# The second gate's scores computed in the output projection, with split weights kept in memory

## What was changed

- The logits of the second gate are taken as a sum. For the part of attention, w_c gets eight more columns, Wc @ middle (middle is the centred gate weight), so that a product of the output projection has 264 columns and its last eight are scores. For the part of the residual, the value product of the attention projection gets eight columns with middle; the result times the row's standard deviation is kept as lx and added.
- The output stage and the second gate are one block. It adds, measures, routes once over all 32 tiles (the first gate's Route class), writes the normed rows and issues the first four gathers itself. There is no transposing of X any more.
- The first experts stage writes the split weights to DRAM (12.6 MB); 2.1 MB of them are read back during the heads, the other 10.5 MB in the new block. The second gate neither loads the plain weights nor splits them.
- The heads stage scales results by half batch (8 heads) and leaves only the last half batch to the new block.
- In the first gate GpSimd makes the low parts of all eight experts (before, VectorE made the last two after routing).
- The value products of the projection have a PSUM bank for each tile and are evicted by the tile.
- Y, the heads' K tiles, VP and the projection's buffers are placed in the weights' room.

```diff
 # the new block (second_gate), cut
+    den_in: den <- OD[last half batch];  raw <- OD;  gate_up(4), gate_up(5)
+    rec -> RD;  wide <- RD;  gate_up(6..15)
+    sp.wait_ge(yhi_done, NG // 2); sp.wait_ge(plo_done, CC * NG // 2)
+    down(0, 0..3);  store(0..3)
+    sp.wait_ge(yhi_done, NG); sp.wait_ge(dlo_done, NG - BY_POOL)
+    down(1, 0..3);  store(4..7)
+            @block.tensor
+                for g in range(NG):
+                    pe.wait_ge(plo_done, CC * (g + 1))     # dlo_done for g >= 6
+                    for u in range(2):
+                        if g >= 1:
+                            pe.wait_ge(x_done, 2 * (g - 1) + u + 1)
+                        for a in (2 * u, 2 * u + 1):
+                            m = three(pe, psW[:, a, 0:CE], y[0], y[1], w)
+                        m.then_inc(summed, 1)
+                route.ranks(pe, 0)
+                route.products(pe)
+            @block.gpsimd
+                for g in range(4):
+                    low(g)
+                pool.wait_ge(y_in, 32)
+                scaled(q, z) x 4
+                for g in range(4, BY_POOL):
+                    low(g)
+                pool.wait_ge(route.slots_done, 1)
+                (wait for all xn stores; the first four gathers)
+            @block.vector
+                route.prepare(dve, T_)
+                dve.wait_ge(den_in, 16)
+                dve.reciprocal(rec[:, :], den[:, :]).then_inc(rec_done, 1)
+                for g in range(5):
+                    add(g)
+                    measure(g)
+                invert(0); add(5); low(6); measure(5); low(7); add(6); measure(6); add(7)
+                route.choices(dve, T_, 0, lg[:, :, :])
+                measure(7)
+                route.begins(dve, T_)
+                route.place(dve, T_, 0)
+                invert(1)
+                route.open_gap(dve, T_, rstd[:, :])
+                route.shift(dve, T_)
+                route.low_places(dve, 0)
+                for i in range(route.CH):
+                    route.block_places(dve, i)
+                route.weights(dve, T_)
+                route.similar(dve, T_)
+                route.slots(dve, T_)
+                route.experts(dve, T_)
 # first experts stage, DMA queue
                         early.load(sp, h_done)
+                        for src, dst, width in ((wgu, w_d[0], CC * 2 * F), (wdn, w_d[1], 2 * CC * C)):
+                            for k in range(2):
+                                for at in range(0, dst.shape[2], width):
+                                    sp.wait_ge(h_done, 20 + 2 * n)
+                                    sp.dma_start(dst[k, :, at:at + width], src[k][:, at:at + width].bitcast(F32)
+                                                 ).then_inc(saved, 16)
 # first gate
-                high(5)
+                for e in range(5, E):
+                    high(e)
                 for i in range(route.CH):
                     route.partitions(act, i)
-                for e in range(BY_POOL, E):
-                    high(e)
 # projection
-                def value(g, u):
-                    for a in range(2):
-                        m = three(pe, psV[u][:, a, :], x[0], x[1], w)
-                    m.then_inc(v_made, 1)
+                def value(g, a):
+                    j, n = g % 2, PER * g + a
+                    if n >= 2:
+                        pe.wait_ge(v_out, 2 * (n - 1))
+                    w = [[w_eff[s][:, c, 3 * C:4 * C + E] for c in range(CC)] for s in range(2)]
+                    three(pe, psV[n % 2][:, 0:C + E], x[0], x[1], w).then_inc(v_made, 1)
+                def value_out(g, a):
+                    act.activation(VP[g // 2][...], psV[n % 2][:, 0:C]..., ACT.Copy).then_inc(v_out, 1)
+                    act.activation(lx[:, n, :], psV[n % 2][:, C:C + E], ACT.Copy, scale=std[:, g, a:a + 1]).then_inc(v_out, 1)
```

More of the change, by code:

```diff
@@ L512, in __init__ @@
         self.slot_i = sb("slot_i", [P, NB], I32)
-        self.psR = [ps(f"psR{j}", [P, 512]) for j in range(2)]
+        self.psR = [ps(f"psR{j}", [P, 512]) for j in range(self.NQ)]
         self.slots_ps = ps("slots_ps", [P, 2, NB])
         self.TOT, self.ONE = 256, 320
-        assert G * E <= self.TOT and self.ONE + NT // 2 * E <= 512 and self.NQ == 2
+        assert G * E <= self.TOT and self.ONE + NT // 2 * E <= 512
         self.sim_in, self.counted, self.ranked, self.gap_done, self.odds_done, self.slots_done = (
@@ L726, in part @@
             return spare[:, room[0] - width:room[0]]
-        xt_flat = [part(CC * W * P) for j in range(RT)]
-        xT = [a.rearrange("p (c n) -> p c n", c=CC) for a in xt_flat]
+        xt_flat = part(RT * CC * W * P)
+        xT = [xt_flat[:, j * CC * W * P:(j + 1) * CC * W * P].rearrange("p (c n) -> p c n", c=CC) for j in range(RT)]
         XA, XB = ([part(W * C).rearrange("p (t c) -> p t c", c=C) for j in range(n)] for n in (RA, RB))
-        lgT = [part(W * P)[0:E, :] for j in range(2)]
+        lg_flat = part(2 * W * P)
+        lgT = [lg_flat[0:E, j * W * P:(j + 1) * W * P] for j in range(2)]
         assert room[0] <= SPARE
-        gate_w, middle = sb("gate", [P, CC, E]), sb("middle", [P, CC, E])
+        gate_w = sb("gate", [P, CC, E])
         stats, mv = sb("stats", [P, NT, 6]), sb("mv", [P, NT, 2])
@@ L805, in _ @@
                 store(6)
+                weights(6)
                 store(3)
-                weights(6)
+                weights(7)
                 store(4)
-                weights(7)
                 store(5)
@@ L898, in _ @@
                 route.exponentials(act)
-                high(5)
+                for e in range(5, E):
+                    high(e)
                 for i in range(route.CH):
                     route.partitions(act, i)
-                for e in range(BY_POOL, E):
-                    high(e)
             @block.gpsimd
             def _(pool):
-                for e in range(BY_POOL):
+                for e in range(E):
                     for n, (h, l) in enumerate(parts(e)):
@@ L980, in _ @@
                     route.block_places(dve, i)
+                route.weights(dve, T)
                 route.similar(dve, T)
@@ L983, in _, with moe @@
                 route.experts(dve, T)
-                route.weights(dve, T)
-                for e in range(BY_POOL, E):
-                    for n, (h, l) in enumerate(parts(e)):
-                        dve.wait_ge(whi_done, 3 * e + n + 1)
-                        dve.tensor_tensor(l, l.bitcast(F32), h.bitcast(F32), ALU.subtract).then_inc(low_done, 1)
-def moe(nc, sh, name, X, weight, x_d, xt_d, out_d, gate_d, sim_d, gu_d, dn_d, xn_d, ys_d, wgu, wdn, consts, out_done, spare, early):
+def moe(nc, sh, name, gate, X, weight, out_d, xn_d, ys_d, wgu, wdn, consts, out_done, early, w_d):
     NT, E, C, F, CC, NB = sh.NT, sh.E, sh.C, sh.F, sh.CC, sh.NB
@@ L1014, in moe @@
         gathered, stored = ([sem(f"{n}{j}") for j in range(R)] for n in ("gathered", "stored"))
-        if x_d is not None:
-            first_gate(nc, sh, name, sem, X, weight, x_d, xt_d, gate_d, sim_d, gu_d, dn_d, xn_d, wgu, wdn, slot_u, block_expert,
-                       spare, consts, xg, gathered)
-        else:
-            gate(nc, sh, name, sem, X, weight, None, gate_d, sim_d, gu_d, dn_d, xn_d, wgu, wdn, slot_u, block_expert, spare, consts)
+        saved = sem("saved") if early is not None else None
+        gate(sem, slot_u, block_expert, xg, gathered)
         with ExitStack() as c1:
@@ L1040, in _ @@
                         early.load(sp, h_done)
+                        n = 0
+                        for src, dst, width in ((wgu, w_d[0], CC * 2 * F), (wdn, w_d[1], 2 * CC * C)):
[4 more added lines that the diff above has]
+                                                 ).then_inc(saved, 16)
+                                    n += 1
+                        sp.wait_ge(saved, 16 * n)
                 @block.gpsimd
@@ L1054, in scatter @@
                                                 y[b % R][:, :], None).then_inc(stored[b % R], 16)
-                    for b in range(0 if x_d is None else R, R):
-                        gather(b)
                     for b in range(NB + 2):
@@ L1227, in __init__ @@
         self.scale = float(sh.DH) ** -0.5
-        self.w_eff = [sb(f"w_eff{k}", [P, sh.CC, 4 * sh.C], F32R) for k in range(2)]
-        self.w_c = [sb(f"w_c{k}", [P, sh.CC, sh.C], F32R) for k in range(2)]
+        self.w_c = [sb(f"w_c{k}", [P, sh.CC, sh.C + sh.E], F32R) for k in range(2)]
+        self.lx = sb("lx", [P, sh.NT, sh.E])
         self.low = sb("mask_low", [P, 2, P], BF16)
@@ L1244, in three, with __init__, place @@
     return m
+class Area:
+    def __init__(self, nc, ctx, name, words):
+        self.nc, self.words = nc, words
+        self.whole = ctx.enter_context(nc.sbuf_tensor(name, [P, words], F32))
+        self.base = nc.sbuf_base - 4 * words
+    def place(self, name, shape, at, d=F32):
```

(129 more changed lines are left out.)

740 lines of the change are left out of this document (254 added, 486 removed).

## The computation

```python
x = x + 0.5 * ffn(layernorm(x))      # first gate + experts
x = x + attn(layernorm(x))           # 16 heads of 16, causal, ends with y @ Wc
x = x + 0.5 * ffn(layernorm(x))      # second gate + experts
# ffn: logits = x @ gate_weight.T; the two best of 8 experts; softmax of the two;
#      an expert that is nobody's first choice is replaced by a similar one;
#      gu = x @ gate_up; h = silu(g) * u; y = h @ down; out = weighted sum of two y
```

## Where the time went without the edit

| what | value |
|---|---|
| median of 3 runs | 1276.69 us (1276.12 to 1279.55) |
| profiled execution: time, span | 1283.12 us, 1281.4 us |
| mean granted TensorE clock | 0.882 |
| busy TensorE / VectorE / ScalarE / GpSimd | 81% / 64% / 54% / 41% |
| HBM read / written | 95.00 MB / 56.89 MB |
| DMA traffic, mean | 120 GB/s |

### One profiled run, no edit

How to read it: one execution, slowest core, us unless ns; L and a number is a source line. 1 busy time by engine, 2 the same in 40 slices (tenths; PEclk the granted TensorE clock), 3 DMA queues, 4 the chain that set the end, 5 groups by cost and what they waited for, 6 DMA issues and landing times. The chain is left out here.

```text
span 1281.4 us, 25626 instructions
## 1 busy us (share of the span) xinstructions
PE 1036.5 (81%) x9238; PEld 726.9 (57%) x9238; DVE 816.1 (64%) x1661; ACT 692.7 (54%) x1540; POOL 530.7 (41%) x707
## 2 busy tenths in 40 slices
PE   5229999997899599999999999996295159999940
PEld 1127888886788345555555555553272148888830
DVE  3983444433785567888888888881176954444428
ACT  2734454543665146777777777776148235555420
POOL 1515777764564211222241232223107237777730
PEclk9669999995899757999999999999597579999975
DMA  9714533324475622334543553631227013333339
GB/s 309 240 59 145 166 103 102 101 87 148 153 243 180 157 51 58 86 72 109 112 107 79 125 111 76 125 81 36 60 68 231 32 41 101 105 102 104 99 121 318
DMA packets 97959, 153.84 MB, mean 120 GB/s; under 512 B 15920, under 2 KB 65840, under 8 KB 97840
## 3 DMA queue, kind: packets, MB, share of 16 engines
q1 hardware_dynamic: 84016, 114.44, 32.4%
q0 software_dynamic: 13824, 37.77, 9.1%
HBM read 95.00 MB, written 56.89 MB: 119 GB/s over the span
## 5 line engine op out<-in xcount | busy, mean ns | idle before, releaser
L1956 ACT ACTIVATE spare<-h_psS 128x512 f32<-128x512 f32 x576 | 312.9, 598 | 103.9 <-PE h_psS L1881 88.1
L1984 DVE TENSOR_REDUCE h_part<-h_psM 128x2 f32<-128x1024 f32 (+3 forms) x256 | 258.1, 1023 | 35.2 <-PE h_psM L1860 22.3
L2020 POOL TENSOR_SCALAR_AFFINE_SELECT spare<-spare 128x256 f32<-128x256 f32 x256 | 99.4, 406 | 325.8 <-ACT spare L1956 325.8
L1908 PE MATMUL h_psO<-spare,a_VP 128*17 128x256 f32 (+3 forms) x3072 | 192.5, 339 | 9.0 <-ACT h_OT L1947 8.5
L1075 PE MATMUL m_psG<-m_wgu,m_x_hi 128*128 x576 | 196.5, 423 | 0.6 <-DVE m_x_lo L1149 0.6
L1860 PE MATMUL h_psM<-h_KT,h_QT 48*128 48x512 f32 (+3 forms) x768 | 170.3, 460 | 16.8 <-DMA h_QT<-a_QD 13.2
L1053 POOL DMA_INDIRECT ys<-m_y,m_slot_u x144 | 142.2, 988 | 75.3 <-ACT m_y L1140 45.0
L1047 POOL DMA_INDIRECT m_xg<-xn,m_slot_u x140 | 135.7, 969 | 83.6 <-SPq L1035 34.3
L1159 DVE TENSOR_TENSOR m_h<-m_act_g,m_psG 128x256 f32<-128x256 f32 x144 | 60.6, 421 | 137.7 <-ACT m_act_g L1133 133.1
L1881 PE MATMUL h_psS<-h_QT,h_KT 49*128 49x512 f32 (+3 forms) x768 | 144.9, 385 | 0.0
L1860 PEld LDWEIGHTS h_psM<-h_KT,h_QT 48*128 48x128 f32 x768 | 77.3, 196 | 108.0 <-issue 84.7
(11 more groups left out here) (313 smaller groups left out, 1676.0 us busy)
## 6 DMA issues: line engine op xcount, KB each, us to landing
xn<-spare SPq DMA_DIRECT2D x16, 512.0 KB, 5.2
p_yg<-ys SPq DMA_DIRECT2D x16, 512.0 KB, 5.5
a_KD<-spare SPq DMA_DIRECT2D x32, 256.0 KB, 3.0
h_KT<-a_KD SPq DMA_DIRECT2D x64, 128.0 KB
h_QT<-a_QD SPq DMA_DIRECT2D x64, 128.0 KB
a_OD<-h_OT SPq DMA_DIRECT2D x128, 64.0 KB, 2.1
m_yg<-ys SPq DMA_DIRECT2D x16, 512.0 KB, 6.8
X<-x SPq DMA_DIRECT2D x8, 512.0 KB, 9.9
```

The costliest lines, as they stand in the source:

```text
L1908: m = pe.matmul(psO[32 * j:32 * j + DH + 1, qh, first // 2:HALF // 2], VP[:, p // PR, kt, 2 * (p % PR) + h, :], src.rearrange("p (t z c) - ...
L1956: act.activation(prob[k % NP][:, h, :], psS[x % NS][:, :], ACT.Exp).then_inc(s_read, 1)
L1984: m = dve.tensor_reduce(out, psM[k % NM][:, :, at:at + n], AX.X, ALU.max, negate=True)
L2020: m = pool.affine_select(block, block, [[0, 2], [1, P]], ALU.is_ge, 0.0, 0, -1)
```

## Forecast, written ahead of the run

A dependent chain, not an engine, was taken to bound the 153.4 us stretch that changes. Joined gate 64 us less, first gate 2 more, paid back 2 for writes and 4 for projection: net near 60, 1217 us, range 1204 to 1233.

## Timing with the edit

New time over old: 0.9701, so faster.

The changed kernel takes 1239.54 us (median of 10 runs, 1231.16 to 1244.75) against 1276.62 us (10 runs, 1272.55 to 1284.89); the ratio is 0.9701, 95% interval 0.9672 to 0.9731. That is 37 us less. The forecast was 1217 us, and its range ended at 1233.

The account below looks back on a forecast made before the run.

Parts of the forecast that it names:

- The joined gate would take 89 us instead of 153: Last attention store to the second routed stage's first transpose: 89 us instead of 153, 64 us less.
- the wait in the middle of the projection for the late half batch: In the joined gate's output projection: 3 us waiting for the late half batch.
- the eight groups alone: Output projection in the joined gate: about 35 us, first group near 5.5, then VectorE at about 4.2 each.
- the way from the last add to the slots: Joined gate's single routing: 36 us, with 5.3 for 32 more one-hot columns and about 10 for choices, statistics, totals, weights.
- experts, barrier and gathers up to the transpose: End of the joined gate: experts, barrier and transpose add 6 us.
- The first gate would get 2 us shorter: Between the first gate's slots and first transpose: VectorE's splits go, booked as 2 us more gain.
- four less one: First gate: VectorE's four microseconds of splits lost, less one for the earlier weights.
- Writing 12.6 MB during the first experts stage would cost 2 us: First experts stage, where 90 GB/s moved and TensorE is the bound: the writing costs perhaps 2 us.
- The feared way to a slower kernel: First experts stage: saved weights delay gathers, 140 us on top, reading back halves the rest; near 1350 us; slower 0.03.
- The projection would cost 4 us: Projection before the heads: smaller evictions on ScalarE and eight more columns cost perhaps 4 us.
- 14.7 MB in the gate would fit: Joined gate: some 14.7 MB must move, taking 60 us at 243 GB/s, inside the 85.
- the 173 and 243: DMA rates in GB/s for the gate's 14.7 MB: 243 takes 60 us; 173 takes 85, binding and costing 5 to 10.

Follow-up runs that it names:

- second trace: The changed kernel run again, unedited, against the kernel before: 1237.19 us against 1277.39 us, ratio 0.9685.

## Looking back

### Why the prediction was right in its direction and wrong in its size

**What made the kernel faster.** The main cause is the joined gate: the time from the last attention eviction to the first transpose of the second experts stage fell from 153.4 us to 96.8 us (95.5 in a second trace), 57 us. Taken one after the other, three parts of it were told apart on the chip. With the split weights kept in DRAM and nothing else changed, it took 139.6 us: 13.8 us come from taking the splits off ScalarE and GpSimd. With all of the change except that the output projection waited for the last half batch, it took 112.3 us: 27.3 us more come from joining gate and projection. This part holds several things that no run separates: no pass that transposes X, scores it and turns the scores back; rows measured while TensorE still projects; one routing in place of four; one barrier less. The output projection works in eight groups of 512 rows, and only the last two need the last half batch of heads; letting the six ready ones start before it is scaled gives the remaining 15 to 17 us.

**Step by step, forecast against measured.**

- *The joined gate would take 89 us instead of 153, a gain of 64.* It took 96.8 and 95.5. The first product came 8.7 us after the last eviction (forecast 8.6). The term that was mis-sized most is the wait in the middle of the projection for the late half batch, whose reciprocals go through DRAM before its results can be scaled; it was put at 3 us with no row behind it. With the reciprocals' trip through DRAM taken out, the time from the first product to the last add fell from 40.1 us (38.9 in the second trace) to 32.4: the wait was worth 6.5 to 7.7 us. The reciprocals took 7.8 us to DRAM and 8.5 us back, GpSimd's in-order queue held two ready groups behind them, and TensorE came back at a lower clock. The trace before had the price of the way out, 7.0 us from the write to the next issue:

```profile
896.43 0.35 SPq L1800 DMA_DIRECT2D a_RD<-h_rec  x1
903.40 1.21 SPq L1804 DMA_DIRECT2D spare<-a_RD  x2
```

  The other terms were off as well, and partly against it: the eight groups alone took 32.4 us (forecast 35), the way from the last add to the slots 39.9 (36), and experts, barrier and gathers up to the transpose 8.2 (6). Without the round trip the stretch took 89.0 us, just the forecast, but that is luck: the forecast held 3 us for a wait, and with the wait gone its terms say 86. The kernel took 1227.35 us there, beside 1237.19.
- *The first gate would get 2 us shorter.* It got 5.5 us longer (4.9 in the second trace), and this sign was the largest single error of a stage in front, 7 us. The forecast counted that VectorE no longer splits the last two experts, and did not ask what GpSimd would be doing at that time. (By its own terms, four less one, it should also have booked 3 us and not 2.) GpSimd's subtractions (the low parts of the weights) ran over VectorE's 32 one-hot columns, small instructions of the routing, which took 14.8 us instead of 8.4. With the splits put back on VectorE the columns took 8.44 us, the stage was 4.8 us shorter and the kernel took 1232.94 us beside 1237.19. While GpSimd subtracted, one column came through for each subtraction, 1.22 us apart; while it was silent they came 0.163 us apart. The page "SBUF — State Buffer" of the Trainium skill, section "Who interferes with whom", says that VectorE and GpSimd share a pair of ports which one instruction holds to its end, and names `tensor_scalar` among the operations that can take it; the trace agrees with its one column for each subtraction. That the port is the mechanism no run here isolates; that GpSimd's work is the cause, the run shows.
- *Writing 12.6 MB during the first experts stage would cost 2 us.* The stage took 4.9 us longer, between 4.2 and 6.6 us in the six traces that have the writing (204.9 to 207.3 us against 200.7), and 4.9 us with the kept weights alone. The feared way to a slower kernel, gathers that starve behind the writes, did not come: between 120 and 280 us the DMA moved 191 GB/s instead of 119, and TensorE was busy for 152.7 us of 160 instead of 155.1. Its waits for gathered rows did not grow (1.7 us against 2.1 between 110 and 270 us), but its pauses without a wait that the profile shows did (5.3 us against 3.0); what the 4.9 us are made of stays open.
- *The projection would cost 4 us.* It cost 5.5. The kernel with the kept weights alone keeps the old projection and took 144.6 us there, against 148.7 to 149.9 with the new one, so the cost is the projection's own. The traces of the kernels before and after split it: the first product of the stage comes 1.5 us later, behind the new work ahead of the loop; the loop up to the last V product takes 2.2 us more, with V evicted in 32 pieces of 378 ns and the scores in 32 of 265 ns on ScalarE, 20.6 us in place of 9.0; and from there to the first score product of the heads, which waits for a load, it is 15.3 us in place of 13.5.
- *14.7 MB in the gate would fit.* They did: at 925 to 935 us the trace shows 409 GB/s, far over the 173 and 243 that the forecast reckoned with, and the last rows were stored before the slots were ready.

**The sum.** The forecast was 64 + 2 - 2 - 4 = 60 us less. The stretches say 57 - 5.5 - 5 - 5.5 + 2 (the second experts stage and the combination) = 43, leaving out the heads, and the medians 37 and 40 (ratios 0.9701 and 0.9685). Of the 17 us between 60 and 43 some 7.5 are the first gate and some 7.5 the joined gate, with 3.5 to 5 of these for the half batch's wait and the rest for its routing and its end, less what the groups saved; 3 are the written weights and 1.5 the projection, and the 2 us of the last two stages go against them. The last 3 to 6 us, between the stretches of one profiled pair and the medians, were not traced; the heads alone differ by more from trace to trace.

So the forecast failed at two steps above all: it let work moved to GpSimd be free for VectorE, where the first gate lost 5 us instead of gaining 2, and it put the wait for the late half batch at 3 us, where it was worth 6.5 to 7.7.

### What to carry to other kernels

Work that is moved to an idle engine is free only if nothing that it collides with is on the path: look at what VectorE does in the very microseconds in which GpSimd gets its new work. When a stage is made to start early on what is ready, let no in-order queue put a ready piece behind the late one; here GpSimd's two ready groups stood behind a transfer, and a wait of 4 us on GpSimd cost 6.5 to 8 us of the stretch (9.8 between the medians). And when a small tensor goes through DRAM and back on a critical chain, take the latency of each way from a row of the same transfer in the trace at hand, and look at what is issued ahead of it on its queue.

### What the runs showed of the hardware

- A write of 32 KB to DRAM took 7.8 us to its semaphore, where a 32 KB load was used 2.2 us after its issue (903.06 to 905.30) and the results' own stores of 64 KB took 2.0 us. The page "DMA: Bandwidth & Descriptors" of the Trainium skill, section "Anatomy of one DMA — SWDGE (gpsimd) path", gives about 2 us of fixed cost for a transfer from another queue than this one, most of it the receipt of the write; the stores agree with that and this write does not. What sets it apart in the trace is the company: 1.5 MB of loads had been issued on its queue in the 2.6 us before it, and it landed just when the traffic had stopped. But the weight loads ahead of it are not the whole of it: such a write took 5.9 us with a single 512 KB load ahead (at 871.67 in the heads of the kernel after) and 6.9 us (64 KB) with two (at 896.43 in the kernel before), so about 1 us more for each load and some 5 us, as an estimate from these three, with none. Six other such writes in the heads, with more loads issued behind them, took 7.3 to 8.9 us. A run with the write issued first was not made, so what makes up these 5 us stays open. The way back, a load of 512 KB that spreads each row over several partitions, took 8.5 us though the DMA engines stood still when it was issued.
- GpSimd's 128x512 subtraction and VectorE's 128x128 bf16 column with a scalar nearly exclude each other: the first takes 1.26 us in either case, the second comes every 0.163 us alone and every 1.22 us beside the first, one for each subtraction.
- A stage of the same instructions, the 450 us of attention heads, varied by 9 us between five traces, and in the four that start it at the same time it was the longer the lower the granted clock was near its start (0.77 to 0.50 between 480 and 500 us). Differences of a few us in one profiled pair say nothing of such a stage.
